# A convolution-and-experts block on one core: half 0's row taps in turned rows, half 1's mixing in two parts

## The edit

For pack 1, x is loaded a second time with its partitions turned by one image (`x_res`), and `xn` of pack 1 is sent from SBUF to SBUF with the same turn (`xn_res`). GpSimd's product of pack 1 reads `xn_res`, and half 0's first row tap reads `x_res` for both packs, so that `xt6` of pack 1 stands in turned rows. VectorE adds bank and `xt6` for packs 0, 1 and 2; the identity matmul and ScalarE's copy stay for pack 3 alone. Half 1's mixing is issued in two parts, the first ahead of half 0's small products and the second behind them. VectorE's turn of half 1's weights stands ahead of `deviations2(0)` (the Newton step of the second norm) instead of behind `scaled_logits`.

```diff
@@ loads (sync engine), behind all others
+            sp.dma_start(x_res[:, 0, :], x_v[:, 0, :]).then_inc(d_res[0], 16)
+            sp.dma_start(x_res[C:128, 1, :], x_v[0:128 - C, 1, :]).then_inc(d_res[1], 16)
+            sp.dma_start(x_res[0:C, 1, :], x_v[128 - C:128, 1, :]).then_inc(d_res[1], 16)
+            sp.wait_ge(s_xn, 1)
+            sp.dma_start(xn_res[C:128, :, :], xn[0:128 - C, 1, :, :]).then_inc(d_xn, 16)
+            sp.dma_start(xn_res[0:C, :, :], xn[128 - C:128, 1, :, :]).then_inc(d_xn, 16)
@@ GpSimd
             def rolled(p):
-
-                pool.tensor_tensor(q_sb[:, p, :, 1:W], xn[:, p, :, 0:W - 1], p4_sb[:, :, 0:W - 1],
+                rows = xn[:, p, :, :]
+                if p == 1:
+                    pool.wait_ge(d_xn, 32)
+                    rows = xn_res[:, :, :]
+                pool.tensor_tensor(q_sb[:, p, :, 1:W], rows[:, :, 0:W - 1], p4_sb[:, :, 0:W - 1],
...
@@ ScalarE
-            def second_pack(h):
-                p = h * PH + 1
+            def last_pack():
+                p = PACKS - 1
...
-            second_pack(0)
             square2(0)
...
-            second_pack(1)
+            last_pack()
@@ VectorE
-                    x_sb[:, p0:p1, :] if j == 1 else acc, ALU.mult, ALU.add)
+                    acc if j != 1 else x_res[:, :, :] if h == 0 else x_sb[:, p0:p1, :], ALU.mult, ALU.add)
...
-            def first_pack(h):
-                p = h * PH
-                dve.wait_ge(s_xt6, COLS6 * (h + 1))
+            def t_added(p):
+                dve.wait_ge(s_xt6, COLS6 * (p // PH + 1))
                 dve.wait_ge(s_conv, p + 1)
...
+            dve.wait_ge(d_res[0], 16)
+            dve.wait_ge(d_res[1], 32)
             row_step(0, 0)
             m_turned(0)
...
-            first_pack(0)
+            t_added(0)
+            t_added(1)
             square_sums2(0)
             square_sums2(1)
+            m_turned(1)
             deviations2(0)
             in_step(0, scaled_logits)
-            m_turned(1)
...
-            first_pack(1)
+            t_added(2)
@@ TensorE
-            def mixed_weights(h):
+            def mixed_weights(h, parts=range(2)):
...
-                for a in range(2):
+                for a in parts:
...
-                ins.then_inc(s_m, 1)
+                if parts[-1] == 1:
+                    ins.then_inc(s_m, 1)
@@ column_taps
-                if steps[-1] < TAPS - 1:
+                if steps[-1] < TAPS - 1 or h == 0:
                     return
...
             column_taps(0, range(MID, TAPS))
+            mixed_weights(1, range(0, 1))
             small_products(0)
             small_products(1)
-            mixed_weights(1)
+            mixed_weights(1, range(1, 2))
             expert_products(0, range(0, 2))
             column_taps(1)
```

More of the change, by code:

```diff
@@ L65, in metaformer_block_kernel @@
         w6_sb = sb("w6_sb", [128, COLS6])
+        x_res = sb("x_res", [128, PH, S])
+        xn_res = sb("xn_res", [128, H, W])
         w7_sb = sb("w7_sb", [128, 2, C * TAPS])
@@ L180, in metaformer_block_kernel @@
             sem(n) for n in ("d_p2", "d_p4", "d_w6", "d_w7", "d_p3", "d_wr", "d_rb", "d_eb"))
+        d_res = [sem("d_res0"), sem("d_res1")]
+        d_xn = sem("d_xn")
         d_out = sem("d_out")
@@ L190, in metaformer_block_kernel @@
             sem(n) for n in ("s_g", "s_gsb", "s_gtp", "s_gts", "s_q", "s_m", "s_mt", "s_conv"))
-        s_t1 = [sem("s_t1v"), sem("s_t1a")]
+        s_t1, s_t1a = sem("s_t1"), sem("s_t1a")
         s_gtv, s_zv = (sem(n) for n in ("s_gtv", "s_zv"))
@@ L273, in wait_t1 @@
         def wait_t1(engine, p):
-            engine.wait_ge(s_t1[p % PH], p // PH + 1)
+            if p < PACKS - 1:
+                engine.wait_ge(s_t1, p + 1)
+            else:
+                engine.wait_ge(s_t1a, 1)
         def group_of(p):
@@ L344, in rolled @@
             def rolled(p):
-                pool.tensor_tensor(q_sb[:, p, :, 1:W], xn[:, p, :, 0:W - 1], p4_sb[:, :, 0:W - 1],
+                rows = xn[:, p, :, :]
[3 more added lines that the diff above has]
+                pool.tensor_tensor(q_sb[:, p, :, 1:W], rows[:, :, 0:W - 1], p4_sb[:, :, 0:W - 1],
                                    ALU.mult).then_inc(s_q, 1)
-                pool.tensor_tensor(q_sb[:, p, :, 0:1], xn[:, p, :, W - 1:W], p4_sb[:, :, W - 1:W],
+                pool.tensor_tensor(q_sb[:, p, :, 0:1], rows[:, :, W - 1:W], p4_sb[:, :, W - 1:W],
                                    ALU.mult).then_inc(s_q, 1)
@@ L444, in gt_out @@
                                ACT.Copy, scale=p3_sb[0:KC[1], 1:2]).then_inc(s_gts, 1)
-            def second_pack(h):
-                p = h * PH + 1
+            def last_pack():
+                p = PACKS - 1
                 act.wait_ge(s_conv, p + 1)
-                act.activation(t1[:, p, :], ps_conv[p][:, 0:S], ACT.Copy).then_inc(s_t1[1], 1)
+                act.activation(t1[:, p, :], ps_conv[p][:, 0:S], ACT.Copy).then_inc(s_t1a, 1)
             def square2(p):
@@ L596, in tokens_scaled @@
                                   ALU.mult).then_inc(s_zv, 1)
-            def first_pack(h):
-                p = h * PH
-                dve.wait_ge(s_xt6, COLS6 * (h + 1))
+            def t_added(p):
+                dve.wait_ge(s_xt6, COLS6 * (p // PH + 1))
                 dve.wait_ge(s_conv, p + 1)
-                dve.tensor_tensor(t1[:, p, :], ps_conv[p][:, 0:S], xt6[:, p, :], ALU.add).then_inc(s_t1[0], 1)
+                dve.tensor_tensor(t1[:, p, :], ps_conv[p][:, 0:S], xt6[:, p, :], ALU.add).then_inc(s_t1, 1)
             def wide(ap):
@@ L899, in column_taps @@
                                             m_t[rows, h, p % PH, d, :], xn[rows, p, :, w0 + off:w1 + off],
-                                            start=(step == 0), stop=(step == TAPS - 1 and turn(p) == 0))
-                        if step == TAPS - 1 and turn(p) == 0:
+                                            start=(step == 0), stop=(step == TAPS - 1 and p < PACKS - 1))
+                        if step == TAPS - 1 and p < PACKS - 1:
                             ins.then_inc(s_conv, 1)
-                if steps[-1] < TAPS - 1:
+                if steps[-1] < TAPS - 1 or h == 0:
                     return
```

## The computation

```python
# x: (16, 32, 16, 16); SHIFTS = TAPS = 7
def conv(x, p2, p3, p4, w6, w7):                       # x already normalised over the channels
    xp = pad(x, rows by 6)
    t1 = stack([xp[:, :, 2*k:2*k + h, :] for k in range(7)], axis=2)
    t3 = p3 * (p2 * t1)
    t5 = roll(p4 * x, 1, axis=3)
    t6 = conv2d(t5, w6, 3 row taps at distance 3, per channel)
    t7 = conv2d(x, w7, 7 column taps)
    t8 = einsum('ncs,nks->nck', x, t3) / sqrt(h*w)
    t9 = einsum('nck,nks->ncs', t8, t7) / sqrt(7*c)
    return t9 - t6

x = x + conv(ln_channels(x), ...)
t = tokens(x)
t = t + experts(ln_tokens(t), ...)   # router of 8 experts, the best 2, softmax over them, weighted sum
```

## The kernel as it stood

| what | value |
|---|---|
| median of 3 runs | 51.57 us (51.54 to 51.85) |
| profiled execution's own time | 51.75 us |
| its span | 49.7 us |
| PE busy | 42.2 us (85%) |
| DVE busy | 34.0 us (68%) |
| POOL busy | 20.4 us (41%) |
| ACT busy | 17.1 us (34%) |
| chain that ended last | PE 68%, DVE 15%, ACT 4%, POOL 3% |
| granted PE clock | 1.00 throughout |

### Profiler output for the unedited kernel

One profiled execution on the slowest core, in us unless ns is written; L12 is line 12 of the kernel. 1 busy time (PEld: TensorE's weight loads), 2 busy tenths in 40 slices (PEclk: granted clock), 3 DMA queues, 4 the chain that ended last, 5 costly groups with the idle time before them and its releaser, 6 DMA issues.

```text
span 49.7 us, 1751 instructions
## 1 busy us (share of the span) xinstructions
PE 42.2 (85%) x690; PEld 33.2 (67%) x690; DVE 34.0 (68%) x118; ACT 17.1 (34%) x48; POOL 20.4 (41%) x47
## 2 busy tenths in 40 slices
PE   0799999997699999999995999999999099799600
PEld 0787479895467995849854867876875087599400
DVE  0203878979488999931469999879999901998500
ACT  4601655085230040315528043781992600200000
POOL 3790000000699970000000002887499998990000
PEclk9999999999999999999999999999999999999999
DMA  0585312223000000000000000000000000006051
GB/s 0 125 266 93 50 25 85 35 79 79 0 0 13 0 0 13 0 0 0 0 0 0 13 7 0 0 0 0 0 13 0 0 7 0 0 0 205 19 161 37
DMA packets 3541, 1.65 MB, mean 33 GB/s; under 512 B 2158, under 2 KB 3534, under 8 KB 3534
## 3 DMA queue, kind: packets, MB, share of 16 engines
q1 hardware_dynamic: 3486, 1.51, 11.7%
q10 hardware_dynamic: 48, 0.03, 0.2%
HBM read 1.02 MB, written 0.52 MB: 31 GB/s over the span
## 4 chain that ended last, share of the span: by engine, by line
PE 68%; DVE 15%; ACT 4%; issue 3%; POOL 3%; POOLq 0%; DVEq 0%
PE bank L897 12%; PE bank L847 11%; PE bank L999 9%; PE bank L1007 8%; PE bank L830 7%; PE bank L922 5%; PE bank L980 4%; PE bank L877 3%; PE bank L908 3%; PE bank L863 2%; PE bank L958 2%; POOL gated L373 2%; DVE gated L743 1%; DVE m_t L564 1%; ACT g_sb L436 1%
## 5 line engine op out<-in xcount | busy, mean ns | idle before, releaser
L373 POOL TENSOR_TENSOR gated<-p_copy,gater 128x512 f32<-128x512 f32 x9 | 9.2, 1047 | 1.3 <-ACT p_copy L477 1.1
L999 PE MATMUL bank<-ident,gated 128*128 128x128 f32 x52 | 6.4, 275 | 1.3 <-POOL gated L373 1.2
L999 PEld LDWEIGHTS bank<-ident,gated 128*128 128x128 f32 x52 | 5.7, 141 | 2.4 <-POOL gated L373 2.1
L346 POOL TENSOR_TENSOR q_sb<-xn,p_sb 128x240 f32<-128x240 f32 x4 | 2.8, 701 | 9.3 <-DVE z_tok L594 9.2
L897 PE MATMUL bank<-xn,m_t 32*32 32x240 f32 (+3 forms) x224 | 6.1, 353 | 0.5 <-DVE m_t L564 0.5
L980 PE MATMUL bank<-we,t 32*128 32x256 f32 x64 | 6.4, 404 | 0.0
L743 DVE TENSOR_TENSOR gated<-bank,gater 128x512 f32<-128x512 f32 x7 | 4.5, 684 | 2.6 <-PE bank L980 2.6
L379 POOL TENSOR_TENSOR gate<-mix,w1st 128x128 f32<-128x128 f32 x2 | 0.8, 412 | 12.5 <-DVE mix L731 12.5
L477 ACT ACTIVATE p_copy<-bank 128x512 f32<-128x512 f32 x9 | 4.9, 594 | 2.9 <-PE bank L980 2.9
L1007 PEld LDWEIGHTS bank<-ident 128*128 128x128 f32 x24 | 4.1, 246 | 2.6 <-POOL ident L324 1.5
L847 PE MATMUL bank<-z_tok,xn_tok 32*32 32x224 f32 (+3 forms) x256 | 5.6, 310 | 0.0
(11 more groups left out here) (106 smaller groups left out, 61.9 us busy)
## 6 DMA issues: line engine op xcount, KB each, us to landing
x_sb<-in_x_dram SPq DMA_DIRECT2D x2, 128.0 KB, 2.1
x_sb<-in_x_dram SPq DMA_DIRECT2D x1, 256.0 KB, 2.7
out_dram<-out_sb SPq DMA_DIRECT2D x2, 128.0 KB, 1.7
out_dram<-out_sb SPq DMA_DIRECT2D x2, 96.0 KB, 1.8
wr_sb<-in_L_ffn_expert_w_dram SPq DMA_DIRECT2D x4, 32.0 KB
p_sb<-in_L_conv_p_dram SPq DMA_DIRECT2D x1, 128.0 KB
w_sb<-in_L_conv_w_dram SPq DMA_DIRECT2D x1, 112.0 KB
w_sb<-in_L_conv_w_dram SPq DMA_DIRECT2D x1, 84.0 KB
```

The costliest lines, as they stand in the source:

```text
L373: pool.tensor_tensor(unit_slot(unit), p_copy[:, k, :, :, :], unit_gates(unit), ALU.mult).then_inc(s_srp, 1)
L999: ins = pe.matmul(ps_y[g][:, col:col + TOK], part.rearrange("p n c -> p (n c)"), ident[:, :], start=first, stop=(tile == last_summed(g) an ...
```

## On the chip

New time over old: 1.027, so slower.

The changed kernel took 53.14 us (median of 4, 52.89 to 54.5) against 51.67 us before; the ratio is 1.027, with a 95% interval of 1.021 to 1.033. It is slower, where 51.3 us was forecast.

A forecast was written before the change was run, and what follows sets the result against it. Between 20 and 31 us a relay of TensorE's work, the second norm and VectorE's routing sets the end. Moving the turn saves 0.57 us, the later norm costs 0.3: about 0.3 us net, 51.3 us, range 50.8 to 52.1 us.

The forecast's parts named there:

- Half 1's turn of the mixing weights: VectorE's 0.64 us turn moves into its wait at 24.34 to 25.20 us; the chain of waits loses 0.57 us.
- routing, not TensorE's column taps, would release the next t1: After the second norm: TensorE's second column taps start earlier, so VectorE's routing steps release pack 2's t1; no separate size.
- The step that failed: SyncE's queue: last send starts at 12.3 us, plus 2.1 us to landing, so xn_res is there at 14.4 us.
- way to the other side: Sends wait until 15.5 us, VectorE's rows and second norm over 1 us late: 52.1 us; slower by over 1%: 0.18.
- The second term that was mis-sized: VectorE's wait before the first turn takes back some 0.3 us of the first row tap's delay (15.4 instead of 14.71 us).

## Afterwards

### Why the prediction was wrong

**The main cause.** The change makes GpSimd's product of pack 1 wait for a copy of `xn` sent from SBUF to SBUF, and that copy landed at 15.7 us instead of the 14.4 us forecast; GpSimd had begun this product at 13.68 us before. With the two sends taken out, GpSimd reading `xn` itself and all else of the change kept, the kernel took 51.12 us, 0.9906 of the time before, where the change took 1.027 of it: the wait costs about 1.9 us (1.027 less 0.9906 is 0.0364, times 51.6 us), which is the whole loss, and the rest of the change is a gain of 0.5 us. With half 1's mixing put back and the sends kept the loss stayed (1.0244).

The profiles of the runs put the landing and the time side by side:

| what differs from the change | GpSimd starts pack 1's product | half 1's scaling starts | ratio to before |
|---|---|---|---|
| (kernel before) | 13.68 us | 20.68 us | 1 |
| no sends | 13.62 us | 20.60 us | 0.9906 |
| sends and x loads ahead of two other loads | 14.67 us | 21.51 us | 1.0004 |
| no second load of x | 14.98 us | 21.82 us | 1.0026 |
| w7 read by plain rows | 15.47 us | 22.30 us | 1.0103 |
| mixing as before | 15.55 us | 22.39 us | 1.0244 |
| the change itself | 15.76 us | 22.59 us | 1.027 |
| sends on ScalarE's queue | 15.96 us | 22.78 us | 1.029 (53.15 / 51.63) |

In the six rows where GpSimd waits for the copy, VectorE's scaling starts 6.82 to 6.84 us after GpSimd, whatever else was changed. It is one chain, and the landing sets it. The starts are of one profiled execution each and the ratios of several. Of the profiled executions alone, the five with the new order of the mixing took 37.1 to 37.2 us more than GpSimd's start. By this the median of 52.21 us with w7 read by plain rows answers to a start at about 15.1 us, an estimate, and not to the 15.47 us of its profile.

**What was right.** Half 1's turn of the mixing weights does fit into VectorE's wait for ScalarE. The forecast was 0.57 us for it; the delay shrinks by 0.49 us over the routing (1.84 us at the Newton step, 1.35 us at half 1's square sums), and without the sends the kernel's span is 0.5 us shorter than before (49.2 against 49.7 us). That routing, not TensorE's column taps, would release the next t1 was right too: TensorE was through with the taps and the matmuls behind them by 30.62 us, VectorE came to pack 2's addition, from between its routing steps, at 30.99 us, and TensorE stood 0.89 us.

**The step that failed: the landing.** The forecast put the start of the last send at 12.3 us, from issues of 0.45 us, and added 2.1 us to landing, the figure of the x loads at the start of the kernel. Measured were 13.78 us for the start, since the first send's issue took 1.60 us, and 1.9 us from there: in this run it is the start that was late, and the 2.1 us was near. The split differs from run to run (0.60 us for the first issue and 2.7 us from the second's start to landing when only the mixing was put back), while the end hardly moves: GpSimd starts at 15.55 us there and at 15.76 us with the change. So what was mis-sized is the whole way from issue to landing at that time of the kernel. The profile before had a nearer row: its loads of router_b and expert_b, issued at 9.36 and 9.86 us, took 3.3 and 3.0 us, not 2.1:

```profile
rb_sb<-in_L_ffn_router_b_dram SPq DMA_DIRECT2D x1, 4.0 KB, 3.3
eb_sb<-in_L_ffn_expert_b_dram SPq DMA_DIRECT2D x1, 16.0 KB, 3.0
```

Their 3.0 to 3.3 us on top of 12.3 us gives 15.3 to 15.6 us, near the measured end, though by another split. That was the forecast's own way to the other side: sends held until 15.5 us, for 52.1 us. The copy did come that late, but the kernel took 53.14 us: that way reckoned with a second norm over 1 us late, and it came 1.84 us late. The next step is a part of this.

**The second term that was mis-sized: what the delay gives back.** The forecast let the wait ahead of the first turn take back 0.3 us of a late row tap. The lines before:

```profile
16.19 0.65 DVE L564 STREAM_TRANSPOSE m_t<-bank 128x448 f32<-128x448 f32 x1 [0.28 <-PE bank L877]
16.76 1.96 DVE L581 SCALAR_TENSOR_TENSOR xt<-q_sb,w_sb,xt 128x416 f32<-128x416 f32 x2
```

Of the 2.10 us by which the tap started late, 1.60 us were left at the first turn (17.79 against 16.19 us), but the next two taps then took 2.28 us instead of 1.96 us; they now ran beside GpSimd's work on pack 3, which before was over at 16.88 us, though no run shows that this is why. At the scaling the delay was 1.91 us again, so only 0.2 us had been given back. By the fixed 6.83 us, a landing at 14.4 us would have put the scaling at 21.2 us, 0.55 us late, and with 0.49 us back from routing the change would have been level, not 0.3 us faster. With the sends and the second load of x moved ahead of the loads of router_b and expert_b the kernel came near that case: GpSimd started at 14.67 us, and the ratio was 1.0004.

**What is shown of the late landing, and what is open.** It isn't only SyncE's queue: issued by ScalarE, with nothing ahead of them there and the second 2.5 us earlier, the sends landed at 15.9 us. It isn't only the tail of w7: read so that it was through by 11 us, GpSimd still waited until 15.47 us in the profiled execution. It isn't only the second load of x ahead of them: without it they landed 0.78 us earlier and still took 3.7 us. Nor is it only that they go from SBUF to SBUF: with the sends left out, the last load of x, from DRAM, was issued at 11.64 us and let VectorE start at 15.21 us.

The delay shows in two forms. In the changed kernel the issue of 1.60 us ended at 13.73 us, the packets of the sends moved from about 14.4 us on, and their 32 semaphore increments came close together, from 15.04 to 15.69 us. On ScalarE's queue nothing held the issues, and 30 of the 32 increments had come by 14.52 us, but the last two came at 15.48 and 15.89 us; from 14.0 to 15.5 us a share of 0.06 to 0.08, one engine of sixteen, carried the rest. The Trainium skill's page "DMA: Bandwidth & Descriptors", section "Issuing engines are not separate DMA queues", says that DMAs of all issuing engines run on the same 16 engines and that a second issuer saves only issue time; the run on ScalarE's queue agrees, with 53.15 us. The same page of the Trainium skill, section "Why a DMA increments its semaphore by 16 and not by 1", says that only the full count means that all data has landed, so one late engine holds a whole transfer; the two late increments of 32 on ScalarE's queue agree.

Both forms stand next to the same packet record, a 16 KB instruction packet of 0.95 to 1.62 us that begins between 11.5 and 13.0 us in all eight traces. Five traces have an issue of 1.0 us or more among the last DMAs of this stretch (1.60 us with the change, 1.97 us without the sends, 1.81 us with the sends earlier in the queue, 1.34 us with w7 by plain rows, 1.02 us with the mixing put back), and in all five it ended 0.36 to 0.38 us after that packet's end. On ScalarE's queue the packet ended at 13.92 us, and from 14.0 to 15.4 us data packets followed one another singly. That this packet holds one engine up, and that engine the rest, is argued from these records and not shown: no run moved the packet or took it away.

### What to carry to other kernels

Price a DMA in the middle of a kernel by rows of the same time in the same kernel, landing included, and not by the first loads, which had nothing issued ahead of them: here 3.0 to 3.3 us stood in the profile beside the 2.1 us that was used. A copy inside SBUF that replaces 0.6 us of TensorE work needs slack for its whole landing time ahead of its consumer; `xn` was ready 3.1 us before GpSimd's old start, and 5.1 us passed until the copy was there. When an engine's waits form a relay, follow a delay through the busy stretches behind it before counting idle time as slack.

### What the runs showed of the hardware that was not expected

- An issue of SyncE that follows other DMAs can take 1.0 to 2.0 us instead of 0.4 to 0.6 us: 1.60 us for the first send with the change, 1.97 us for the last load of x where no sends followed, and 1.02, 1.34 and 1.81 us for the second send where only the mixing was put back, where w7 was read by plain rows and where the sends stood earlier in the queue. It ended 0.36 to 0.38 us after the end of a 16 KB instruction packet in all five, whichever DMA it was.
- Moving the sends to an idle queue and issuing the last 2.5 us earlier made the landing 0.2 us later: 30 of 32 semaphore increments were there by 14.52 us, and the last came at 15.89 us.
